# One region per expert for all tokens: a mixture-of-experts loop dispatched in four batches

**Trace summary.** One profiled execution on the slowest core, in us unless ns is written; L12 is line 12 of the kernel. 1 busy time (PEld: TensorE's weight loads), 2 busy tenths in 40 slices (PEclk: granted clock), 3 DMA queues, 4 the chain that ended last, 5 costly groups with the idle time before them and its releaser, 6 DMA issues.

```text
span 413.9 us, 7640 instructions
## 1 busy us (share of the span) xinstructions
PE 352.3 (85%) x2287; PEld 293.1 (71%) x2287; DVE 216.3 (52%) x649; ACT 176.8 (43%) x347; POOL 222.1 (54%) x264
## 2 busy tenths in 40 slices
PE   1999999991799979799735999999999999999920
PEld 0566665530388969696414999999999999999910
DVE  3376554245346486882351454545545547657406
ACT  2354453513124433266612554555545454554505
POOL 3366433201677728678776077777774443444540
PEclk9999999997699999899985999999999999999975
DMA  7990000006322258004414232232142523341126
GB/s 230 274 261 10 2 0 0 0 6 153 101 53 51 53 165 267 27 27 120 164 52 116 72 106 85 77 91 79 53 116 79 154 71 89 118 121 62 65 96 240
DMA packets 27596, 40.40 MB, mean 98 GB/s; under 512 B 5876, under 2 KB 17544, under 8 KB 27016
## 3 DMA queue, kind: packets, MB, share of 16 engines
q1 hardware_dynamic: 21704, 30.17, 26.3%
q0 software_dynamic: 4544, 9.38, 6.7%
q10 hardware_dynamic: 1312, 0.40, 0.4%
HBM read 23.69 MB, written 14.12 MB: 91 GB/s over the span
## 4 chain that ended last, share of the span: by engine, by line
PE 76%; DMA 6%; DVE 6%; POOL 5%; issue 3%; ACT 1%; ACTq 1%; SPq 1%; POOLq 0%; DVEq 0%
PE psum L1126 20%; PE psum L1109 12%; PE psum L897 8%; PE psum L990 7%; PE psum L1100 6%; POOL xs_dram L644 4%; PE psum L878 3%; PE psum L886 3%; PE psum L963 3%; PE psum L1004 3%; PE psum L1092 2%; DMA rwc<-in_rwc 2%; PE psum L984 2%; PE psum L909 1%; PE psum L1019 1%
## 5 line engine op out<-in xcount | busy, mean ns | idle before, releaser
L666 POOL DMA_INDIRECT y_dram<-shared,idx_scatter x78 | 74.7, 958 | 67.8 <-DVE xgt_hl L1425 49.4
L644 POOL DMA_INDIRECT xs_dram<-images,idx_dispatch x64 | 62.6, 978 | 18.8 <-issue 18.4
L828 ACT ACTIVATE shared<-psum 128x384 f32<-128x384 f32 x78 | 38.5, 493 | 49.9 <-PE psum L1126 49.9
L1126 PE MATMUL psum<-RS,xgt_hl 128*128 x156 | 56.6, 363 | 0.3 <-issue 0.3
L1126 PE MATMUL psum<-w_hi,xgt_hl 128*128 x156 | 53.3, 342 | 0.0
L1126 PE MATMUL psum<-w_lo,xgt_hl 128*128 x156 | 40.7, 342 | 0.0
L1439 DVE COPY shared<-psum 128x256 f32<-128x256 f32 (+1 forms) x40 | 16.7, 418 | 44.0 <-PE psum L1092 39.0
L963 PE MATMUL psum<-RS,coef 128*128 128x512 f32 x48 | 19.7, 488 | 17.4 <-DMA RS<-r_dram 11.5
L570 POOL TENSOR_TENSOR buf<-star 128x512 f32<-128x512 f32 (+1 forms) x8 | 10.1, 1268 | 45.0 <-DVE star L1176 45.0
L897 PE MATMUL psum<-images,sp 128*64 128x256 f32 x288 | 33.4, 386 | 0.0
L990 PE MATMUL psum<-inv,shared 128*128 128x256 f32 x128 | 31.7, 393 | 0.0
(11 more groups left out here) (168 smaller groups left out, 707.2 us busy)
## 6 DMA issues: line engine op xcount, KB each, us to landing
shared<-xs_dram SPq DMA_DIRECT2D x78, 65.0 KB, 1.8
star<-in_w SPq DMA_DIRECT2D x2, 1536.0 KB, 9.1
rw<-spec SPq DMA_DIRECT2D x8, 256.0 KB, 3.6
turned_b<-spec SPq DMA_DIRECT2D x8, 256.0 KB, 4.1
spec<-y_dram SPq DMA_DIRECT2D x8, 256.0 KB, 4.2
out<-T SPq DMA_DIRECT2D x8, 256.0 KB, 2.1
star<-y_dram SPq DMA_DIRECT2D x8, 256.0 KB, 4.1
spec<-in_w SPq DMA_DIRECT2D x1, 1536.0 KB, 8.1
```

Source lines behind the costliest of these rows:

```text
L644: pool.indirect_dma_start(xs_dram, bass.IndirectOffsetOnAxis(ap=idx_dispatch[:, g, k, t:t + 1], axis=0), XR[:, g * G_PAIRS + t // 4, t % 4 ...
L666: pool.indirect_dma_start(y_dram, bass.IndirectOffsetOnAxis(ap=idx_scatter[:, j:j + 1], axis=0), yo[:, j % BUFS * P:j % BUFS * P + P], Non ...
L828: act.activation(silu[n % 2], p_h1[n % 2][:, 0:HID], ACT.Silu).then_inc(S["f_silu"], 1)
L1126: mm = pe.matmul(h[:, 0:HID], xgt[j // 2 % 2][xs][:, j % 2 * P:j % 2 * P + P], w_hl[ws][:, cols], start=(n == 0), stop=(n == 2))
```

**Starting point.**

| | us |
|---|---|
| median of three runs | 414.07 |
| the profiled execution | 415.63 |
| its span, first to last instruction | 413.9 |
| start of the first loop matmul | 223.37 |
| last scatter issued | 397.90 |

**Reference program.**

```python
def _L0_ffn_ref(x, gate_w, w1, w3, w2):              # x: 16 x 256 tokens x 128
    gate_logits = xf @ gate_w.T                      # N x 8
    weights, indices = jax.lax.top_k(gate_logits, 2)
    weights = jax.nn.softmax(weights, axis=-1)
    combine = zeros((N, E)).at[arange(N)[:, None], indices].add(weights)
    for e in range(8):
        h = jax.nn.silu(xf @ w1[e].T) * (xf @ w3[e].T)   # N x 384
        y = h @ w2[e].T                                  # N x 128
        out = out + combine[:, e:e + 1] * y
x = x + conv(_ln_c(x)); t = t + _L0_ffn_ref(_ln_t(t))
```

**Change tried.** There is one region per expert for all tokens, with room for 4096 rows and one tile. The tokens are dispatched in four batches of eight tiles, each with its own choice, rank and placement; the counts of the batches before are summed on DVE (`q_run`) and added by one more matmul in `rank`. The loop has 71 tiles in 36 steps, in four rounds that begin at tiles 0, 8, 24 and 40. The first three rounds hold only whole tiles, as many as are certain to be full after that batch; the last holds the rest. Each round has its own tables (`table_numbers`, `table_rows`). The tables of rounds 0 and 1 are made ahead of the loop, those of 2 and 3 in it, after steps 5 and 6, and 9 and 10. The fourth batch is chosen after `x_low(1)`, and ranked and placed at step 1. The pads are written once, ahead of tile 36. The buffer of y tiles grows from 8 to 24 tiles. No result is joined in the loop: all eight pairs are read back after it. In phase B TensorE's `turn_tokens` moves ahead of `branch(i, u, 0)`, `gating` ahead of `branch(i, u, 1)`, and ACT's `gate_copy` ahead of its first `branch_copy`. The exponential of the score difference moves behind the loop. GpSimd's dispatches in phase B go from four in each of phases 4 to 7 to four, four and five in phases 5 to 7. The core of the diff, the removed lines mostly left out since they stand above:

```diff
-GROUPS = 2
-G_PAIRS = PAIRS // GROUPS
-G_TILES = TILES // GROUPS
+BATCHES = PAIRS // 2
+B_TILES = TILES // BATCHES
 BUFS = 8
+Y_BUFS = 24
 ROW = DIM + 2
-REGION = G_TILES * P + P
-G_ROWS = E * REGION + E * P
-G_RUN = (2 * G_TILES * P + E * (P - 1)) // P
-G_STEPS = (G_RUN + 1) // 2
-G_SLOTS = 2 * G_STEPS
-STEPS = GROUPS * G_STEPS
-WORDS = G_SLOTS // BUFS
+REGION = NTOK + P
+ROWS = E * REGION + E * P
+RUN_TILES = (2 * NTOK + E * (P - 1)) // P
+STEPS = (RUN_TILES + 1) // 2
+FIRST = (0, 8, 24, 40, 72)
 NOBODY = 1000.0
...
-PART_LOAD = G_STEPS + 8
-JOIN_AT = (G_STEPS + 7, G_STEPS + 9, G_STEPS + 13, G_STEPS + 15)
+RANK_STEP = 1
...
+            def pads():
+                sp.wait_ge(S["q_tables"], BATCHES)
                 for e in range(E):
...
+            def first_of_round(r):
+                sp.wait_ge(S["q_tables"], r + 1)
+                sp.wait_ge(S[f"d_out{r}"], 16 * 2 * B_TILES)
+                if r == BATCHES - 1:
+                    sp.wait_ge(S["pad_far"], 16)
+                    sp.wait_ge(S["pad_in"], 16 * E)
+            first_of_round(0)
+            for j in range(BUFS):
+                load(j)
             sp.wait_ge(S["b_cross"], 2 * PAIRS)
             sp.dma_start(w2s, io["w2"]).then_inc(S["w2_in"], 16)
+            for j in range(BUFS, RUN_TILES):
+                if j == FIRST[-2] - 4:
+                    pads()
+                if j in FIRST:
+                    first_of_round(round_of(j))
+                load(j)
+            for b in range(Y_BUFS // 2):
+                sp.wait_ge(S[f"y_out{b}"], 16 * sum(len(tiles(q)) for q in range(b, STEPS, Y_BUFS // 2)))
+            for i in range(PAIRS):
+                load_results(i)
             out_pairs = io["out"].rearrange("(i p q) d -> i p (q d)", p=P, q=4)
...
+            def dispatch(n):
                 for m in range(n):
+                    b, t, k = next(places)
+                    pool.wait_ge(S["q_place"], b + 1)
+                    pool.indirect_dma_start(xs_dram, bass.IndirectOffsetOnAxis(ap=idx_dispatch[:, b, k, t:t + 1], axis=0),
+                                            XR[:, 2 * b + t // 4, t % 4, :], None).then_inc(S[f"d_out{b}"], 16)
+            places = ((b, t, k) for b in range(BATCHES) for t in range(B_TILES) for k in range(2))
             def phase_b(i, u):
...
+                if i in (5, 6):
+                    dispatch(4)
+                if i == 7:
+                    dispatch(5)
             spatial(0, 0)
             spectral(0, 0)
             for i in range(PAIRS):
                 phase_b(i, i % 2)
             inv_std_tokens(PAIRS - 1, 1)
+            dispatch(3 + 2 * B_TILES)
...
+                if p < 6:
+                    dispatch(4)
                 for j in tiles(p - 2):
                     scatter(j)
...
-                branch_copy(i, u, 0)
                 if i >= 2:
                     gate_copy(i - 2, u)
+                branch_copy(i, u, 0)
                 branch_copy(i, u, 1)
                 if i > 0:
...
                                       scale=mix[:, k, 4 * i + t:4 * i + t + 1])
+            act.wait_ge(S["q_ready"], 1)
+            act.activation(q_exp, q_diff, ACT.Exp).then_inc(S["q_exp_done"], 1)
...
+                if i in (4, 6):
...
+                out = rank_at(batch, B_TILES + 1)
+                counts = q_cnt[:, batch * B_TILES:(batch + 1) * B_TILES, :]
+                if batch > 0:
+                    pe.matmul(out, ones[:, :], q_run[:, batch, :].unsqueeze(1).to_broadcast([P, B_TILES + 1, E]),
+                              start=True, stop=False)
+                for t in range(B_TILES):
+                    pe.matmul(out[:, t:, :], ones[:, :], counts[:, t, :].unsqueeze(1).to_broadcast([P, B_TILES + 1 - t, E]),
+                              start=(batch == 0 and t == 0), stop=False)
+                pe.matmul(out[:, 0:B_TILES, :], tri[:, :], counts, start=False, stop=True).then_inc(S["q_rank"], 1)
...
-                branch(i, u, 0)
                 if i >= 2:
                     turn_tokens(i - 2, u)
+                branch(i, u, 0)
                 if i + 1 < PAIRS:
                     filters(i + 1, (5,))
-                if i == 4:
-                    rank(0, 0, 0, G_TILES // 2, i)
-                if i == 6:
-                    rank(1, 0, G_TILES // 2, G_TILES, i)
-                branch(i, u, 1)
                 if i >= 2:
                     gating(i - 2, u)
+                if i in (4, 6):
+                    pe.wait_ge(S["b_t"], i)
+                    rank(i // 2 - 2)
...
             def transpose_x(q):
                 wait_step(pe, x_low_done, q - 1)
+                if q == RANK_STEP + 2:
+                    rank(BATCHES - 1)
+                if q == RANK_STEP + 3:
+                    pe.wait_ge(S["q_place"], BATCHES)
                 for n, j in enumerate(tiles(q)):
-                    pe.wait_ge(S[f"g_x{j % BUFS}"], 16 * use(j))
+                    pe.wait_ge(S[f"g_x{j % BUFS}"], 16 * (j // BUFS + 1))
                     mm = pe.transpose(p_x[:, n * P:(n + 1) * P], xg[j % BUFS], ident[:, :])
...
                         mm = pe.matmul(h[:, 0:HID], xgt[j // 2 % 2][xs][:, j % 2 * P:j % 2 * P + P], w_hl[ws][:, cols],
                                        start=(n == 0), stop=(n == 2))
                 mm.then_inc(S["f_h"], 1)
...
-            pe.wait_ge(S["q_read"], 2)
+            pe.wait_ge(S["q_place"], 3)
             pe.reg_load(word_reg, tile_experts[0:1, 0:1])
...
+                if batch + 1 < BATCHES:
+                    dve.wait_ge(S["q_count"], batch + 1)
+                    then(dve.tensor_reduce(q_step, q_cnt[:, t0:t1, :].rearrange("p t e -> p e t"), AX.X, ALU.add))
+                    if batch == 0:
+                        then(dve.tensor_copy(q_run[:, 1, :], q_step))
+                    else:
+                        then(dve.tensor_tensor(q_run[:, batch + 1, :], q_run[:, batch, :], q_step, ALU.add))
...
+            def table_numbers(r):
+                n = FIRST[r + 1] - FIRST[r]
+                whole = r == BATCHES - 1
+                if whole:
+                    then(dve.tensor_tensor(pad_at[0:1, :], q_total[r][0:1, :], q_first[0:1, :], ALU.add))
+                then(dve.tensor_scalar(q_e32[:, :], q_total[r], float(P - 1 if whole else 0), None, ALU.add))
+                then(dve.tensor_scalar(q_e32[:, :], q_e32[:, :], 7, 7, ALU.logical_shift_right, ALU.logical_shift_left))
+                then(dve.tensor_copy(q_have, q_e32[:, :]))
+                then(dve.tensor_tensor(q_new, q_have, q_used[:, 0:E], ALU.subtract))
+                then(dve.tensor_tensor_scan(q_end, q_one, q_new, 0.0, ALU.mult, ALU.add))
+                then(dve.scalar_tensor_tensor(out=q_step, in0=q_used[:, 1:E + 1], scalar=float(REGION), in1=q_have,
+                                              op0=ALU.add, op1=ALU.subtract))
+                past = by_tile(q_jcmp, n)
+                number = q_expert[:, FIRST[r]:FIRST[r + 1]]
+                then(dve.tensor_tensor(past, over_experts(q_tile[:, 0:n], n), over_tiles(q_end, n), ALU.is_ge))
                 then(dve.tensor_reduce(number, past, AX.X, ALU.add))
+                then(dve.scalar_tensor_tensor(out=q_digit[0:1, 0:n], in0=number[0:1, :], scalar=float(E - 1),
+                                              in1=q_power[0:1, 0:n], op0=ALU.min, op1=ALU.mult))
+                then(dve.tensor_reduce(q_wordf[0:1, 0:n // BUFS], q_digit[0:1, 0:n].rearrange("p (n b) -> p n b", b=BUFS),
                                        AX.X, ALU.add))
+                then(dve.tensor_copy(tile_experts[0:1, FIRST[r] // BUFS:FIRST[r + 1] // BUFS], q_wordf[0:1, 0:n // BUFS]))
                 then(dve.tensor_scalar(number, number, -1.0, float(E), ALU.mult, ALU.add))
+            def table_rows(r):
+                n = FIRST[r + 1] - FIRST[r]
+                past = by_tile(q_jcmp, n)
+                then(dve.tensor_tensor(past, past, over_tiles(q_step, n), ALU.mult))
+                then(dve.tensor_reduce(q_row[:, 0:n], past, AX.X, ALU.add))
+                dve.scalar_tensor_tensor(out=tile_rows[0:1, FIRST[r]:FIRST[r + 1]], in0=q_row[0:1, 0:n],
+                                         scalar=q_used[0:1, 0:1], in1=q_tile[0:1, 0:n], op0=ALU.add, op1=ALU.add)\
                     .then_inc(S["q_tables"], 1)
+                dve.wait_ge(S["q_tables"], r + 1)
+                if r + 1 < BATCHES:
+                    then(dve.tensor_tensor(q_end, q_end, q_new, ALU.subtract))
+                    then(dve.tensor_scalar(q_end, q_end, -1.0, float(n * P), ALU.mult, ALU.add))
+                    then(dve.scalar_tensor_tensor(out=q_end, in0=q_end, scalar=0.0, in1=q_new, op0=ALU.max, op1=ALU.min))
+                    then(dve.tensor_tensor(q_used[:, 0:E], q_used[:, 0:E], q_end, ALU.add))
...
+                if i == PAIRS - 1:
+                    table_numbers(0)
+                    table_rows(0)
                 if i >= 2:
                     logit_copy(i - 2, u)
                 if i in (3, 5):
```

(25 more changed lines are left out.)

276 lines of the change are left out of this document (82 added, 194 removed).

**After the run.** Change in run time: -2.9%.

The changed kernel takes 402.55 us (median of four runs, 402.05 to 403.17); the kernel before took 414.56 us beside it (four runs). The ratio is 0.9708, 95% interval 0.9688 to 0.9727, so it is 12.0 us faster. The forecast was 400.8 us, with a range of 393.5 to 407.5: direction and size are right, though part of the agreement is luck (see the part on why the prediction was right). The profiled execution took 402.05 us around a span of 400.2, where its working gave 402.3.

A forecast was written before the change was run, and what follows sets the result against it. A serial front, a loop bound by TensorE, and a tail of DVE, ACT and DMA. -14.9 - 6.1 - 0.2 + 1.5 + 6.4 + 0 = -13.3 us from 414.07 gives 400.8 us, range 393.5 to 407.5.

The forecast's parts named there:

- Part 1: The expert loop: seven tiles fewer, 71 instead of 2 x 39, at full value since TensorE has no idle time: -14.9 us.
- Part 2: Start of the loop: at 217.3 instead of 223.37, set by w2's landing, -6.1 us; from there to step 3, -0.2 us.
- Part 3: DVE builds tables 2 and 3 inside the loop, gate products 0.5 and 1.0 us late: +1.5 us.
- Part 4: Tail after the loop: four more pairs joined there, at DVE's 1.59 us each: +6.4 us, upper bound 8.7.
- Part 5: Phases 3 to 7, small work reordered: earlier logits gain nothing as DVE meets GpSimd's additions: 0, bounds -4.4 and +1.
- A: Phases 4 and 6: early logits do help, both TensorE idles go, 4.4 us more gained, 396.4 us; chance 0.2.
- B: Loop starts at about 213, w2 landing sooner or not last: up to 4 us more gained, 397 us; chance 0.07.
- C: DVE's table steps and the tail cost their upper bound: 3 us and 2.3 us more, 406 us; chance 0.15.
- D: GpSimd's 122 indirect DMAs become the bound, slower than before from 1.59 us each, 421 us at 1.65; chance 0.03.

**Why the prediction was right, point by point.**

- **Part 1, -14.9.** Right. Steps 3 and 35 are 139.0 us apart; less the 1.7 us of the late steps that is 137.3, where 137.9 was said, so the term is -15.5. Undisturbed steps take 4.30 us (rows 6 gave 4.32, and 4.31 was taken); the last two are shorter, 4.19 and 4.09. The kernel with one step fewer was 4.1 us faster.
- **Part 2, -6.1 and -0.2.** Right in mechanism and size: the loop starts at 216.84 (217.3 was said), behind w2, which took 7.92 us (8.1 was said). One step of the working was wrong and did little harm: the extra dispatch ahead of the last variance step pushes nothing back, since the dispatches ahead of it begin 1.4 us earlier (187.11 against 188.48). The first behind that step starts at 195.51, as before (195.55), and not at 196.8. Of these 1.3 us, 0.3 are lost again to the first load (3.1 us behind the third dispatch, not 2.8) and 0.6 to the issue of eight loads (6.71 us, not 6.13); and the sum of its own terms for the issue of w2 is 208.3, not 208.6. Taking the landing time measured under the same load beside it, and not the transfer rate of an idle moment, was the choice that mattered: by 363 GB/s the start would have been given as 213.5. The kernel with w2 first confirms that this wait was on the path: its loop starts 4.1 us earlier. From the start to step 3 it is 12.3 us, 0.3 less than before (0.2 was said). The first step ran at the lower clock level again (4.20 us for twelve matmuls that take 2.09 later).
- **Part 3, +1.5.** Right: steps 7 and 11 are late by 0.6 and 1.1 us, 1.7 together (0.5 and 1.0 were said), and splitting the tables took out just that. DVE's operations of the numbers run without a gap from 243.39 to 246.08, the gate product starts at 246.11, and TensorE's products at 247.00: the chain is the one predicted.
- **Part 4, +6.4.** Measured +6.9. The size came from DVE's 1.59 us a pair, which is what the trace has again; the 0.5 beyond it are, about, DVE's waits for the loads of the second and third pair, longer here (pairs 2.51 and 1.95 us apart, before 2.27 and 1.60). That loads and sends might share the DMA engines was the upper bound, 8.7; the runs show that the two limits stand side by side.
- **Part 5, 0.** This is the term that was mis-sized: +1.8 us by the two profiled executions (+1.4 to +1.8 with the other traces of the changed order), outside its bounds of -4.4 and +1. What the prediction says of the choice holds: the lock between DVE and GpSimd is real, and the earlier logits shorten the two waits by 1.1 us only. What it put at nothing without a reason is the rest of the new order: the gating product no longer covers ACT's copy (0.69 us twice), and the phases ahead of the first choice take 0.9 us more. The end of the weight split, 208.17 against 209.92, is 1.75 us earlier, of which 1.4 had been given to the third rank; it lies under the wait for w2.
- **Rivals.** A did not come: the waits behind the choice are 1.83 and 1.68 us. They go without the additions, and the time is then 397.2 us, where A said 396.4. B did not come, since SyncE's order is as read; with w2 first the loop starts at 212.7. C was too high: the table steps cost 1.7 us, not 3, and the tail 6.9, not 8.7. D did not come: GpSimd's operations are 1.26 us apart, and its scatters catch up: in the loop it waits 33.1 us in all for results to send. The kernel with 8 buffers shows how close the cover is: rival D should have asked for the buffers as well as for the price of one operation.

Span for span the sum was off by 0.4 us (-13.3 against -13.7), and that closeness is in part luck: between the profiled executions, 1.9 us were gained ahead of the first projection, where nothing was changed that bears on it, and this offsets part 5. Against the medians the sum is 0.4 to 1.3 us too good (-12.9 and -12.0). The other 0.5 of the 1.75 us between forecast and median come from the kernel before, whose median is 414.56 with a fourth run and was 414.07 with three.

**What to carry to other kernels.**

Price a loop by its undisturbed step, and the start of a loop by the order of its queue: when one wait is shortened, read which transfer now stands last in the same queue, and move it ahead if nothing before it needs the place. Time an engine's short operations where they meet another engine's long ones, since an operation of 0.22 us took 1.24 here. Compare two traces between marks inside the stretch that was changed, not by their spans: here the same code reached its first projection anywhere within 2 us. And when an order is undone to see what it was worth, undo it on every engine: an order kept on one of them makes waits that neither kernel has.

**What the runs showed of the hardware that was not expected.**

A stall of 1.83 us on TensorE was followed by a stretch with a granted clock of 0.84 over 11 us in which it looks fully busy: the busy share hid the loss, the number of matmuls (66 against 78) showed it. A stall of 1.97 us in the kernel before was not followed by one. Loads and stores together moved 391 GB/s in the tail, above the 363 of the earlier trace rows, a window ahead of the first send, in which DVE had joined next to nothing.
